# Rebuilding the quantised stage and freeing the scatters of the mixture stages in an eight-stage gated transformer

### What is the reference?

```python
# layer 0: weights quantised to -1, 0, 1 and activations to 8 bits
def _weight_quant(w):
    scale = 1.0 / jnp.clip(jnp.mean(jnp.abs(w)), 1e-05)
    return jnp.clip(jnp.round(w * scale), -1.0, 1.0) / scale
def _act_quant(x):
    scale = 127.0 / jnp.clip(jnp.max(jnp.abs(x), axis=-1, keepdims=True), 1e-05)
    return jnp.clip(jnp.round(x * scale), -128.0, 127.0) / scale
def _bitlinear(x, w):
    return jnp.einsum('bsi,oi->bso', _act_quant(x), _weight_quant(w))
gate = jax.nn.silu(_bitlinear(x, w_gate))           # 256 -> 1024
up = _bitlinear(x, w_up)
y0 = _bitlinear(gate * up, w_down)                  # 1024 -> 256
# layer 1: top 1 of 8 experts (swiglu, 1024 wide, the last one empty), and a shared expert for all tokens
# layer 2: top 1 of 8 experts (relu with biases, 1024 wide)
# layer 3: second layernorm for the router, top 2 of 8 experts (gelu, 512 wide)
x = x + jnp.tanh(g_ffn[0]) * y0(_layernorm(x))      # and so on for the other layers
```

### What was edited?

In the quantised stage the tokens are normalised and quantised two batches (of two tiles) ahead. GpSimd subtracts the mean and scales (`normalise`), VectorE finds the step, ScalarE multiplies by the scale and adds the rounding constant (`scale_x`, `scale_h`), and GpSimd or VectorE subtracts it again into bfloat16. The clips to 127 and -128 are dropped, since the scale is taken from the row's own largest value. ScalarE casts the weights, and the third matrix is prepared during the first tile. Almost all buffers are doubled, and the inner rows of tile n - 1 are turned after the gate and up multiplications of tile n have been issued.

In the mixtures the tables have one spare row per tile in front, so that no two scatters share a row, and the wait between scatters goes. The second statistics of layer 3 follow after all normalisations. One table of marks moves from VectorE to ScalarE, the last comparison is made in two halves, and in layers 2 and 3 the tiles' experts are worked out after the tokens' places.

```diff
@@ quantised stage, GpSimd, new
+                for t in range(TB):
+                    last = pool.tensor_scalar(xn[:, par, t], X[:, b, t], mv[:, par, t, 0:1], rstd[:, par, t:t + 1],
+                                              ALU.subtract, ALU.mult)
+                pool.tensor_scalar(xq[:, par], xm[:, par], MAGIC, None, ALU.subtract).then_inc(xq_ready, 1)
@@ quantised stage, TensorE
+            for n in range(NT):
+                if n:
+                    turn_h(n - 1)
+                if n + 1 < NT:
+                    gate_up(n + 1)
+                if n == 1:
+                    pe.wait_ge(weights_ready, 3)
+                if n:
+                    down(n - 1)
+                if n % TB == 0 and n and n // TB + 1 < B:
+                    turn_x(n // TB + 1)
@@ quantised stage, ScalarE
+            def scale_h(n):
+                act.wait_ge(hsc_ready, n + 1)
+                wait_for(act, hq_ready, n - 1)
+                act.activation(ha[:, n % 2], h[:, n % 2], ACT.Identity, bias=magic[:, 0:1],
+                               scale=hsc[:, n % 2:n % 2 + 1]).then_inc(ha_ready, 1)
+            for n in range(NT):
+                if n:
                     copy_h(n - 1)
+                if n + 1 < NT:
+                    silus(n + 1)
+                if n == 0:
+                    round_weights(2)
+                scale_h(n)
+                b, t = n // TB + 2, n % TB
+                if t == 1 and b < B:
+                    scale_x(b)
+                if n % TB == 0 and n and n // TB + 1 < B:
+                    copy_x(n // TB + 1)
@@ quantised stage, VectorE
-                dve.tensor_scalar(ha[:], h[:], hsc[:], 127.0, ALU.mult, ALU.min).then_inc(hstep.sem, 1)
-                hstep.wait(dve, n, 5)
-                dve.tensor_scalar(ha[:], ha[:], -128.0, MAGIC, ALU.max, ALU.add).then_inc(hstep.sem, 1)
-                hstep.wait(dve, n, 6)
-                hqT_ready.wait(dve, n, 0)
-                dve.tensor_scalar(hq[:], ha[:], MAGIC, None, ALU.subtract).then_inc(hq_ready.sem, 1)
+            for n in range(NT):
+                hidden(n)
+                if n == 0:
+                    mean_weight(2)
+                    dve.tensor_tensor(wgate[:], wmean[:, 2:3], gate, ALU.mult).then_inc(wgate_ready, 1)
+                    clip_weights(2)
+                b, t = n // TB + 2, n % TB
+                if b < B:
+                    if t == 0:
+                        statistics(b)
+                    else:
+                        steps_of(b)
+                        factors(b)
+                quantise_h(n)
+                if n:
+                    add_residual(n - 1)
+            add_residual(NT - 1)
@@ mixtures, GpSimd
             for b in range(B):
                 deviation(b)
-                if second_norm and b:
-                    deviation2(b - 1)
             if second_norm:
-                deviation2(B - 1)
+                for b in range(B):
+                    deviation2(b)
             def scatter(i):
                 pool.wait_ge(y_copied, i + 1)
-                if i:
-                    y_out[(i - 1) % 3].wait(pool, (i - 1) // 3 + 1)
@@ mixtures, VectorE
             else:
                 tile_counts()
-                tile_experts()
+                tile_ends()
                 slots()
                 slot_tiles()
+                tile_experts()
                 mark()
-                places(0, J).then_inc(marks_ready, 1)
+                places(0, J // 2).then_inc(marks_ready, 1)
+                places(J // 2, J).then_inc(marks_ready, 1)
```

More of the change, by code:

```diff
@@ L678, in tile_rows @@
     return dram.rearrange("b (t p) d -> (b t) p d", p=P)[n]
[L681 to L718, removed]
 F0 = 1024
@@ L741, in quantised_ffn_phase @@
         winv = m.sb("winv", [P, 3])
-        wfac = m.sb("wfac", [P, 3])
-        ones = m.sb("ones", [P, P])
+        wgate = m.sb("wgate", [P, 1])
+        magic = m.sb("magic", [P, 2])
         identb = m.sb("identb", [P, P], BF16)
         X = consts["x"]
[L746 to L755, removed]
-        silu = m.sb("silu", [P, 2, HALF])
[L757 to L766, removed]
+        stats = m.sb("stats", [P, 2, TB, 6])
+        mv = m.sb("mv", [P, 2, TB, 2])
+        veps = m.sb("veps", [P, 2, TB])
+        rstd = m.sb("rstd", [P, 2, TB])
+        xn = m.sb("xn", [P, 2, TB, D])
+        amax = m.sb("amax", [P, 2, TB])
+        step = m.sb("step", [P, 2, TB])
+        sc = m.sb("sc", [P, 2, TB])
+        fac = m.sb("fac", [P, 4, TB, 2])
+        xm = m.sb("xm", [P, 2, TB, D])
+        xq = m.sb("xq", [P, 2, TB, D], BF16)
+        xqT = m.sb("xqT", [P, 2, KC, S], BF16)
+        silu = m.sb("silu", [P, 2, HALF])
+        h = m.sb("h", [P, 2, F0])
+        ha = m.sb("ha", [P, 2, F0])
+        hq = m.sb("hq", [P, 2, F0], BF16)
+        hqT = m.sb("hqT", [P, 2, FC0, P], BF16)
+        hmax = m.sb("hmax", [P, 2])
+        hstep = m.sb("hstep", [P, 2])
+        hsc = m.sb("hsc", [P, 2])
+        hfac = m.sb("hfac", [P, 4])
         ps_g = m.psum("ps_g", [P, 2, HALF])
@@ new lines, in quantised_ffn_phase @@
+        eps_added = m.sem("eps_added")
+        rstd_ready = m.sem("rstd_ready")
+        xn_ready = m.sem("xn_ready")
+        amax_ready = m.sem("amax_ready")
+        step_ready = m.sem("step_ready")
+        sc_ready = m.sem("sc_ready")
+        fac_ready = m.sem("fac_ready")
+        xm_ready = m.sem("xm_ready")
+        xq_ready = m.sem("xq_ready")
+        xq_turned = m.sem("xq_turned")
+        xqT_copied = m.sem("xqT_copied")
+        gate_ready = m.sem("gate_ready")
+        up_ready = m.sem("up_ready")
@@ new lines, in quantised_ffn_phase @@
+        silu_ready = m.sem("silu_ready")
+        h_ready = m.sem("h_ready")
+        hmax_ready = m.sem("hmax_ready")
+        hstep_ready = m.sem("hstep_ready")
+        hsc_ready = m.sem("hsc_ready")
+        hfac_ready = m.sem("hfac_ready")
+        ha_ready = m.sem("ha_ready")
+        hq_ready = m.sem("hq_ready")
+        hq_turned = m.sem("hq_turned")
+        hqT_copied = m.sem("hqT_copied")
+        y_ready = m.sem("y_ready")
+        sum_ready = m.sem("sum_ready")
+        stored = m.sem("stored")
@@ L797, in quantised_ffn_phase, with wait_for, tile_of @@
         gate = consts["gates"][:, gate_col:gate_col + 1]
         block = m.block()
+        def wait_for(engine, sem, count):
+            if count > 0:
+                engine.wait_ge(sem, count)
+        def tile_of(n):
+            return X[:, n // TB, n % TB]
         @block.sync
@@ new lines, in quantise, with out_factor @@
+            def quantise(b):
+                par = b % 2
+                pool.wait_ge(xm_ready, b + 1)
+                wait_for(pool, xq_turned, b - 1)
+                pool.tensor_scalar(xq[:, par], xm[:, par], MAGIC, None, ALU.subtract).then_inc(xq_ready, 1)
+            def out_factor(n):
+                pool.wait_ge(hstep_ready, n + 1)
+                if n == 0:
+                    pool.wait_ge(wgate_ready, 1)
+                wait_for(pool, sum_ready, n - 3)
+                pool.tensor_tensor(hfac[:, n % 4:n % 4 + 1], wgate[:], hstep[:, n % 2:n % 2 + 1],
+                                   ALU.mult).then_inc(hfac_ready, 1)
@@ L816, in _ @@
+            pool.memset(magic[:, 0:1], MAGIC).then_inc(magic_set, 1)
+            pool.memset(magic[:, 1:2], -MAGIC).then_inc(magic_set, 1)
+            normalise(0)
+            normalise(1)
+            quantise(0)
+            quantise(1)
+            for n in range(NT):
+                b, t = n // TB + 2, n % TB
+                if t == 0 and b < B:
+                    normalise(b)
+                out_factor(n)
+                if t == 1 and b < B:
+                    quantise(b)
         @block.tensor
@@ L817, in _, with average @@
         def _(pe):
[L818 to L826, removed]
+            def average(i):
+                pe.wait_ge(sum_done, i + 1)
+                pe.matmul(ps_y[:, 0, i:i + 1], consts["ones"][:], wsum[:, i:i + 1], start=True,
+                          stop=True).then_inc(mean_ready, 1)
@@ L827, in turn_x @@
+            def turn_x(b):
+                pe.wait_ge(xq_ready, b + 1)
+                wait_for(pe, xqT_copied, b)
                 for k in range(KC):
-                    last = pe.transpose(ps_x[:, k * P:(k + 1) * P], xq[:, k * P:(k + 1) * P], identb[:])
-                last.then_inc(xqT_ready.sem, 1)
+                    for t in range(TB):
+                        last = pe.transpose(ps_x[:, (k * TB + t) * P:(k * TB + t + 1) * P],
+                                            xq[:, b % 2, t, k * P:(k + 1) * P], identb[:])
+                last.then_inc(xq_turned, 1)
@@ L831, in gate_up @@
             def gate_up(n):
-                xqT_copied.wait(pe, n, 1)
-                h_ready.wait(pe, n, 0)
+                b, t = n // TB, n % TB
+                pe.wait_ge(xqT_copied, b + 1)
                 for c in range(2):
+                    wait_for(pe, h_ready, 2 * n + c - 1)
```

(157 more changed lines are left out.)

192 lines of the change are left out of this document (73 added, 119 removed).

### What does the profiler show before the change?

The page is one execution under the profiler, slowest core; times in us unless marked ns, Lnnn a source line. Parts: engine busy times, 40 slices in busy tenths (PEclk is TensorE's granted clock), DMA queues, the critical chain, the costliest instruction groups (busy, mean ns, idle before and its releaser), DMA issues. The chain is left out here.

```text
span 2122.5 us, 27369 instructions
## 1 busy us (share of the span) xinstructions
PE 1513.0 (71%) x9756; PEld 1113.7 (52%) x9764; DVE 825.8 (39%) x2177; ACT 604.3 (28%) x1280; POOL 479.4 (23%) x612
## 2 busy tenths in 40 slices
PE   3678776255558799999994577776699647448773
PEld 2344343123335555799993345445598635437662
DVE  3667674788746331111113444443200154430002
ACT  1244333122266111111111244433233244112221
POOL 3313100000138200011111322101122127413331
PEclk7678776566669699999997799886799968569997
DMA  5544320100161320098872734301799543157775
GB/s 151 117 82 88 65 46 1 60 1 0 58 210 61 139 119 8 24 348 314 320 278 95 144 68 91 69 10 40 249 345 335 197 134 73 41 164 238 247 252 184
DMA packets 136475, 290.08 MB, mean 137 GB/s; under 512 B 15235, under 2 KB 93925, under 8 KB 121189
## 3 DMA queue, kind: packets, MB, share of 16 engines
q1 hardware_dynamic: 128276, 266.31, 41.2%
q0 software_dynamic: 8064, 22.03, 3.1%
HBM read 253.71 MB, written 34.57 MB: 136 GB/s over the span
## 5 line engine op out<-in xcount | busy, mean ns | idle before, releaser
L1937 PE MATMUL f_ps_a<-f_xT,f_wup 128*128 128x128 f32 x2064 | 257.6, 281 | 0.9 <-ACT f_xT L2007 0.9
L1937 PEld LDWEIGHTS f_ps_a<-f_xT,f_wup 128*128 128x128 f32 x2064 | 248.3, 198 | 2.4 <-ACT f_xT L2007 1.7
L1950 PE MATMUL f_ps_y<-f_wdown,f_hT 128*128 128x256 f32 x1032 | 238.2, 381 | 3.3 <-issue 3.3
L1950 PEld LDWEIGHTS f_ps_y<-f_wdown,f_hT 128*128 128x128 f32 x1032 | 191.0, 192 | 26.3 <-issue 3.7
L1838 POOL DMA_INDIRECT y_rows<-f_y,f_row x84 | 82.9, 987 | 482.3 <-ACT f_y L2033 239.9
L435 PE MATMUL a_ps_t<-a_q_stack,a_k_stack 99*128 99x256 bf16 x512 | 118.2, 323 | 88.0 <-DMA a_q_stack<-m_parts 52.1
L435 PEld LDWEIGHTS a_ps_t<-a_q_stack,a_k_stack 99*128 99x128 bf16 x512 | 41.4, 106 | 162.5 <-DVE a_masked_s L598 49.8
L424 PE MATMUL a_ps_n<-a_k_stack,a_q_stack 96*128 96x256 bf16 x512 | 105.8, 304 | 26.5 <-DVE a_maxima L584 14.5
L588 DVE TENSOR_REDUCE a_maxima<-a_ps_n 128x2 f32<-128x512 f32 x128 | 82.3, 688 | 106.6 <-PE a_ps_n L424 105.3
L531 ACT ACTIVATE a_probs<-a_masked_s 128x512 f32<-128x512 f32 x128 | 80.0, 629 | 152.4 <-DVE a_masked_s L598 151.8
L584 DVE CUSTOM_DVE_ANT_0 a_junk<-a_ps_n,a_mask 128x256 f32<-128x256 f32 x256 | 94.6, 420 | 60.1 <-PE a_ps_n L424 60.1
(11 more groups left out here) (290 smaller groups left out, 2670.8 us busy)
## 6 DMA issues: line engine op xcount, KB each, us to landing
f_wup<-in_f_experts SPq DMA_DIRECT2D x44, 1024.0 KB, 8.0
f_wdown<-in_f_experts SPq DMA_DIRECT2D x23, 1028.0 KB, 6.5
f_wdown<-in_f_experts SPq DMA_DIRECT2D x23, 1024.0 KB, 5.0
f_wup<-in_f_experts SPq DMA_DIRECT2D x46, 512.0 KB, 8.6
f_wup<-in_f_experts SPq DMA_DIRECT2D x78, 256.0 KB, 4.3
f_wdown<-in_f_experts SPq DMA_DIRECT2D x39, 512.0 KB, 4.6
a_q_stack<-q_parts SPq DMA_DIRECT2D x96, 128.0 KB, 7.0
m_lb<-m_rows SPq DMA_DIRECT2D x8, 1024.0 KB, 6.1
```

What stands on the lines that cost most here:

```text
L1937: last = pe.matmul(bank[:, q % 2, f * P:(f + 1) * P], wup[:, i % sets, half, col:col + P], xT[:, i % 2, k, :], start=(k == 0), stop=(k == ...
L1950: last = pe.matmul(ps_y[:, v % 2, 0:D], hT[:, i % 2, f * P:(f + 1) * P], wdown[:, i % sets, f * D:(f + 1) * D], start=(f == 0), stop=(f == ...
```

### How fast was the old version?

| what | value |
| --- | --- |
| median of 3 runs | 2118.38 us (2112.23 to 2120.72) |
| profiled execution | 2124.38 us, its span 2122.5 us |
| TensorE busy | 1513.0 us, 71% of the span |
| VectorE busy | 825.8 us, 39% |
| ScalarE busy | 604.3 us, 28% |
| GpSimd busy | 479.4 us, 23% |
| granted TensorE clock, mean | 0.818 of full speed |
| mean DMA rate | 137 GB/s |

### What did the forecast say?

VectorE's serial work was taken to bound the quantised stage, and scatters waiting for landings layer 3's mixture; 68 + 5 + 32 + 8 + 2 = 115 us saved leaves 2003 us, between 1972 and 2034 us.

### What happened to the run time?

New time over old: 0.9454, so faster.

The changed kernel takes 1999.49 us (median of 4 runs, 1997.67 to 2008.67) against 2118.62 us for the kernel before on the same chip: a ratio of 0.9454 with a 95% interval of 0.9428 to 0.9481, about 119 us less. The profiled execution spans 1998.0 us against 2122.5 us, 124.5 us less.

A forecast was written before the change was run, and what follows sets the result against it.

The forecast's parts named there:

- both of its mechanisms: Quantised stage: VectorE's serial work binds, 68 us to save; layer 3's mixture: scatters waiting for landings bind, 32 us to save.
- three of its terms: Forecast savings: 68 us in quantised tiles, 5 us from overlapped weight preparation, 32 us in layer 3's mixture.
- The quantised stage is bound by VectorE's serial work: Quantised stage: VectorE busy 8.4 of 10.07 us a tile, 5.4 us after the change; 16 tiles save about 68 us.
- The round trip: Quantised stage: product, gate matmul, silu, scaling, cast, residual, next product; 5.4 us at full clock, 6.5 at half, 5.8 taken.
- Earlier weight preparation: Quantised stage: preparing weights overlapped with other work saves a further 5 us.
- the passes that leave VectorE: Quantised stage: normalisation, three token passes and two of three inner-row passes go, leaving VectorE an estimated 5.4 us a tile.
- Layer 3's scatters: Layer 3's mixture: 39 scatters, each waiting for the previous landing, bind at 5.23 us a tile; 4.4 us after, saving 32 us.
- layer 1's DMA share of 0.87: Layer 3's mixture: at the share layer 1 ran at, a tile takes 4.75 us, less later; 4.4 us taken.
- The small terms: Layer 3's second statistics moved after the normalisations, about 8 us, and the last comparison in two halves, about 2 us.
- Second statistics after the normalisations: Layer 3's mixture: the new order drops most of the 1.80 us waits of each batch, about 8 us.
- the halved comparison: In the mixtures: making the last comparison in two halves gives about 2 us.
- Layers 1 and 2: Mixtures of these layers: little gain, since TensorE was busy all 140.70 us of layer 1's stretch.

### Why was the prediction right?

The prediction, 2003 us, was 3.5 us from the measured 1999.49 us, and both of its mechanisms were borne out. That it came so close is partly luck: three of its terms had the wrong size (60 us measured where 68 us were forecast, 10 us for 5 us, 41.5 us for 32 us), and the errors cancelled in part.

**The main cause.** The kernel is faster by 119 us because VectorE's queue no longer sets the quantised stage and because scatters of layer 3 no longer wait for one another. With the old quantised stage put back whole, the kernel took 2069.79 us, 70.3 us more than the 1999.49 us after the change; with only the wait between scatters put back, it took 2043.19 us, 43.7 us more. Together that is 114 of the 119 us, with a few us of noise in each.

**The quantised stage is bound by VectorE's serial work: right, and right for the round trip too.** The prediction put VectorE's own work after the change at 5.4 us a tile; it came to 4.79 us. The round trip that the change makes, of product, gate multiplication, silu, scaling and cast, was estimated at 5.4 us at full clock, and a tile takes 5.35 us at a clock of 1.00, with token work beside it or without. The step that missed was the size: the prediction took 5.8 us, between full and half clock, since the clock had been 0.67. Its 6.5 us at half clock no run shows. The steady saving was larger than forecast, but the first two tiles took 9.81 and 6.62 us (the third weight matrix is prepared in the first), so that the 15 intervals between tiles average 5.78 us. From the first product to the end of the stage the saving was 60.0 us, against a forecast of 68 us. Earlier weight preparation was under-sized: the first product comes 23.65 us after the stage's start instead of 34.05 us, 10.4 us against a forecast of 5 us.

**What the stage's gain is made of.** The prediction spoke of the passes that leave VectorE as one thing. The runs split what they are worth, in part. Dropping two clip passes and no longer waiting 1.1 us for the deviation (the inverse root of the variance, from GpSimd) brought the old stage from 10.03 to 7.79 us a tile, and the kernel 34.7 us, without any pass on another engine. Putting the moved passes back on VectorE, with the rest as changed, cost only 13.8 us. Issuing the gate and up multiplications and the silus in the old order cost nothing that the total shows (1999.6 us). The remaining 22 us or so lie between the lean old stage (160.2 us in its trace) and the changed one with the passes back (138.5 us). By these traces about 7 us are weights prepared earlier (the first product comes 26.9 us after the stage's start instead of 33.6 us), and about 15 us lie in the tiles, where token work in pairs has fewer small instructions (6.9 us a tile against 7.8 us); those two weren't run alone.

**Layer 3's scatters: the mechanism was right, the term too small.** 32 us were forecast, and the stretch from first gather to last scatter lost 41.5 us. The failing step was to take layer 1's DMA share of 0.87 as what layer 3 could reach: it ran at 0.93 and 0.90, and a tile takes 4.10 us instead of the forecast 4.4 us. Nor was the 79% that TensorE was busy true of the whole loop: it held for the first 100 us, and the next 100 us had 70%. What limits the loop now is by the traces mostly TensorE, busy 96% of the first half at a granted clock of 1.00, though no run tests that and the DMA share is close to it. The prediction had each scatter waiting for the landing of the one before; it left out that a scatter that waits also holds back the gather issued behind it. With the wait put back and two more buffers for gathered rows the kernel took 2029.26 us. So by the totals 13.9 of the 43.7 us were late gathers (11 us by the traces), and 29.8 us were the chain of landings.

**The small terms.** Second statistics after the normalisations and the halved comparison were put at 8 and 2 us; the stretch to the first gather lost 9.3 us, 7.7 us of it at the second statistics. This was read from the traces only. Layers 1 and 2 gained little, as forecast: with the attention stages of layers 1 to 3 they lost 3.4 us, and in traces of two kernels that share these stages word for word they differ by 6.7 us. What they gained lies in layer 2's scatters: its stretch from first gather to last scatter took 183.87 us before and 179.02 us after, and 182.83 us with the wait put back, while layer 1's took 327 us each time.

### What carries over to other kernels?

Before moving work to another engine, look for work and waits that the bound engine needn't have at all: here two dropped passes and a 1.1 us wait, taken out of the old stage, gave two and a half times what the moved passes gave on top of everything else. A serialisation for safety, like a wait for the scatter before because padding rows share an address, can be bought off with a few rows of memory (39 here); count what stands behind the wait in the same queue as well. When a tile's period doesn't change although work beside it ends, as the 5.35 us here, look for a round trip between engines before taking more off the busiest one: with the scaling of the inner rows put back on VectorE, a tile without token work took 4.87 us.

### What did the runs show of the hardware?

TensorE's granted clock in the quantised stage was 1.00 where it had been 0.67. Tiles follow each other faster there (TensorE is busy 65% of the stretch instead of 56%), and its busy time per tile fell from 5.6 to 3.5 us for the same multiplications. With the moved passes back on VectorE the clock was 0.78, and with the gate and up multiplications in the old order 0.93 (means over stretches at either of its levels, 1.2 and 2.4 GHz; 1.00 is the upper one). No run isolates what raised it.

One instruction of GpSimd takes longer beside a cast of VectorE. In the timeline of GpSimd of the kernel after, the deviation's power (two elements per row) takes 0.72 us at the stage's start and 1.25 us where it begins together with VectorE's cast of the inner rows (438.07 us), as it does in all five batches of the middle:

```profile
373.65 0.72 POOL L799 TENSOR_TENSOR f_rstd<-f_veps,all_minus_half 128x2 f32<-128x2 f32 x1
...
438.08 1.25 POOL L799 TENSOR_TENSOR f_rstd<-f_veps,all_minus_half 128x2 f32<-128x2 f32 x1
```

The 0.53 us were off the path here: GpSimd then stood idle 2.28 us before its next cast. The Trainium skill, "SBUF — State Buffer", section "Who interferes with whom", says that VectorE and GpSimd share a pair of ports, that a VectorE instruction in a two-port mode, which `tensor_scalar` can enter, contends for it, and that whoever issues first holds it for the whole instruction while the other is blocked. The trace agrees in direction; which mode the cast ran in is not shown, and no run here isolates it.
